# Second products of a transformer layer as seven half-size products per pair of token groups, on eight cores

### What is the reference?

```python
xn = _layernorm(x, axis=-1)
x = x + attention(xn, Wq, Wk, Wv, Wo) + ffn(xn)

def attention(x, Wq, Wk, Wv, Wo):
    Q, K, V = x @ Wq, x @ Wk, x @ Wv
    logits = einsum('bqd,bkd->bqk', Q, K) * d_k ** (-0.5)
    attn = softmax(where(causal, -inf, logits), axis=-1)
    return einsum('bqk,bkd->bqd', attn, V) @ Wo

def ffn(x):
    hidden = x @ W1 + b1
    imag = w_imag * sin(theta + hidden * 0.1)
    quantum_phase = cos(theta) * w_real + sin(theta) * w_imag
    return relu(hidden + quantum_phase * imag * 0.1) @ W2 + b2
```

### What was edited?

Groups 0 to 3 keep their form, but from unit 64 on the ReLUs run on ScalarE. Groups 4 to 15 are taken as six pairs of 512 tokens. A first product is eight matmuls of 512 columns over both groups of a pair (two slots), and its sine, hidden sum and ReLU are 512 wide. The second product of a pair is treated as a 2 x 2 block product: rows are the two groups, the inner dimension is the two halves of the hidden features, columns are the two halves of D. It is computed by seven block products instead of eight, each of 16 chunks times two token tiles of 512 columns, from sums and differences of activations (VectorE, bf16) and of W2 blocks. The weight combinations are built once by VectorE in slots 68 to 125, written to DRAM, and loaded again for each pair in blocks of 512 KB through a ring of five places in SBUF, where W2 lay; twelve blocks of the last pair go to where W1 lay. VectorE adds or subtracts each finished product to one or two quarters of the output. The attention's output product (Wo) is taken into four of the seven. Chunks of the seven products ("items", two matmuls each) are dealt out at 1.8 a slot as their inputs become ready, and no number of them depends on where the exponentials stand.

```diff
+G0 = 4
+NSUP = (NG - G0) // 2
+HALF = NCF // 2
+S0 = G0 * NCF
+NW = S0 + NSUP * NCF
+SEND = S0 + 2 * NCF * NSUP
+NRING = 5
+STAGED_AT = 68
+KEPT_AT = 104
...
-UNITS += [(g, c) for g in range(2, NG) for c in range(NCF)]
+UNITS += [(g, c) for g in range(2, G0) for c in range(NCF)]
...
-    return 4 <= u < RELU_ACT and u % 2 == 0
-
-
-ACT_RELUS = [u for u in range(NU) if on_act(u)]
+    return (4 <= u < RELU_ACT and u % 2 == 0) or u >= 64
...
+CHAINS = (3, 6, 4, 2, 5, 7, 1)
+PIPE = {(s, m): (7 * s + j) % 2 for s in range(NSUP) for j, m in enumerate(CHAINS)}
+OUT_OF = {3: ((0, 1, 1), (1, 1, 1)), 6: ((1, 1, 1),), 4: ((1, 0, 1), (0, 0, 1)),
+          2: ((1, 0, 1), (1, 1, -1)), 5: ((0, 1, 1), (0, 0, -1)), 7: ((0, 0, 1),),
+          1: ((1, 1, 1), (0, 0, 1))}
+LAST_OF = {m: "o" if m in (6, 2, 5, 7) else HALF - 1 for m in CHAINS}
+SUM_OF = {6: ("21", "11", -1), 2: ("21", "22", 1), 5: ("11", "12", 1), 7: ("12", "22", -1),
+          1: ("11", "22", 1)}
+LHS_OF = {3: "11", 4: "22", 6: "z6", 2: "21", 5: "z5", 7: "12", 1: "11"}
...
+def products(s):
+
+    both = (0, 1)
+    chain = lambda m: [(s, m, c, both) for c in range(HALF)] + (
+        [(s, m, "o", both)] if LAST_OF[m] == "o" else [])
+    if s == 0:
+        order = [(s, m, c, both) for c in range(HALF) for m in (3, 6)] + [(s, 6, "o", both)]
+    else:
+        order = chain(3) + chain(6)
+    order += [(s, 4, c, both) for c in range(5)]
+    for c in range(HALF - 5):
+        order += [(s, 2, c, both), (s, 4, c + 5, both)]
+    order += chain(2)[HALF - 5:] + chain(5) + chain(7)
+    if s < NSUP - 1:
+        return order + chain(1)
+    return order + [(s, 1, c, (t,)) for t in both for c in range(HALF)]
...
+def ready(s, m, c):
+
+    if c == "o":
+        return start_of(s, 0) + (36 if m in (6, 2) else 8)
+    if m == 3:
+        return start_of(s, c) + 6
+    if m == 4:
+        return start_of(s, HALF + c) + 6
+    return start_of(s, (0 if m == 6 else HALF) + c // 2 * 2 + 1) + 8
...
+def items_in_time():
+    order = [item for s in range(NSUP) for item in products(s)]
+    at, acc, nxt, slot, empty = {}, 0.0, 0, S0, {}
+
+    def may_go(s, m, c, tiles):
+        j = 7 * s + CHAINS.index(m)
+        return ready(s, m, c) <= slot and (c != 0 or empty.get(j - 2, 0) <= slot)
+
+    while nxt < len(order):
+        acc = min(acc + (1.8 if slot < SEND else 4.0), 7.0)
+        while acc >= 1 and nxt < len(order) and may_go(*order[nxt]):
+            at.setdefault(slot, []).append(order[nxt])
+            s, m, c, _ = order[nxt]
+            if c == LAST_OF[m]:
+                empty[7 * s + CHAINS.index(m)] = slot + len(OUT_OF[m]) + 1
+            nxt += 1
+            acc -= 1
+        slot += 1
+    return at
...
+def blocks_of_weights():
+
+    first, last = {}, {}
+    for n, (slot, (s, m, c, _)) in enumerate(ITEM_LIST):
+        if c != "o":
+            first.setdefault((s, m, c // 4), slot)
+            last[s, m, c // 4] = (slot, n + 1)
+    ring = [b for b in first if not (b[0] == NSUP - 1 and b[1] in LATE)]
+    place = {b: (i % NRING, i // NRING + 1) for i, b in enumerate(ring)}
+    at = {}
+    for i, b in enumerate(ring):
+        if i < NRING:
+            at.setdefault(118 + 2 * i, []).append((b, None))
+        else:
+            slot, n = last[ring[i - NRING]]
+            at.setdefault(slot + 1, []).append((b, n))
+    return place, at
...
+    ws = dram("ws", [7 * 4 * 128, 4 * 512], BF16, kind="Internal")
...
+            def first_wide(w, half):
+                s, c = divmod(w - S0, NCF)
+                if half == 0:
+                    if c == 0:
+                        wait_tokens(G0 + 2 * s + 1)
+                    e.wait_ge(s_u, w - 1)
+                for k in range(4 * half, 4 * half + 4):
+                    mm = e.matmul(
+                        psW[w % 2][:], w1_block(c, k), xs[s % 2][:, :, k, :],
+                        start=(k == 0), stop=(k == NCD - 1), skip_group_check=True)
+                if half == 1:
+                    mm.then_inc(s_first, 1)
...
+            def product(s, m, c, tiles):
+                if c == "o":
+                    g = G0 + 2 * s + (m in (6, 2))
+                    e.wait_ge(s_o, 2 * g + 2)
+                    if m in (6, 7):
+                        e.wait_ge(s_wos, 1)
+                    lhs = o_of(g)
+                    rhs = {6: WoS_sb, 7: WoS_sb, 2: Wo_sb[:, 0:512], 5: Wo_sb[:, 512:D]}[m]
+                else:
+                    if m == 3:
+                        e.wait_ge(s_relu_act, RELU_NO[S0 + NCF * s + c])
+                    elif m == 4:
+                        e.wait_ge(s_relu_act, RELU_NO[S0 + NCF * s + HALF + c])
+                    elif c % 2 == 0:
+                        e.wait_ge(s_zsum, SUM_NO[s, m, c // 2])
+                    if s == NSUP - 1 and m in LATE:
+                        if c == 0:
+                            e.wait_ge(l_tail[m], 16 * 4)
+                    elif c % 4 == 0:
+                        i, turn = RING_PLACE[s, m, c // 4]
+                        e.wait_ge(l_ring[i], 16 * turn)
+                    at = c % 2 * 256
+                    lhs = granule(s, LHS_OF[m], c // 2)[:, at:at + 256]
+                    rhs = weights_of(s, m, c)
+                for t in tiles:
+                    if c == 0:
+                        bank_left(s, m, t)
+                    mm = e.matmul(psO[2 * PIPE[s, m] + t][:], lhs[:, t * 128:(t + 1) * 128], rhs,
+                                  start=(c == 0), stop=(c == LAST_OF[m]), skip_group_check=True)
+                mm.then_inc(s_item, 1)
...
+            def hidden_wide(w):
+                c = (w - S0) % NCF
+                e.wait_ge(s_sin, w + 1)
+                e.wait_ge(s_relu_act, RELU_NO[max(w - 2, S0 - 1)])
+                if w == S0 + 1:
+                    left_w2(e, U2_COL // D)
+                e.scalar_tensor_tensor(
+                    u2_wide[w % 2], ss_wide[w % 2], Rp_sb[:, c:c + 1], psW[w % 2][:],
+                    ALU.mult, ALU.add).then_inc(s_u, 1)
...
+            def build(m, c):
+
+                block = lambda r, h: W2_sb[:, (HALF * r + c) * D + h * 512:
+                                           (HALF * r + c) * D + (h + 1) * 512]
+                n = BUILD_NO[m, c] - 1
+                if m == 4:
+                    e.wait_ge(l_w2[PIECE_OF[c]], 16)
+                    e.wait_ge(l_w2[PIECE_OF[HALF + c]], 16)
+                if m in (3, 1):
+                    e.wait_ge(s_second, TURN_DONE[TURN_CALL[NU - NCF + c]])
+                    e.wait_ge(s_build, BUILD_NO[7, c])
+                    e.wait_ge(l_plain, 16 * 8)
+                    out_block = block(0, 1) if m == 3 else block(0, 0)
+                else:
+                    if n >= NSTAGE:
+                        e.wait_ge(l_stage[n % NSTAGE], 16 * (n // NSTAGE))
+                    out_block = staged(n)
+                x, y, op = {3: ((0, 1), (1, 1), ALU.subtract), 4: ((1, 0), (0, 0), ALU.subtract),
+                            6: ((0, 0), (0, 1), ALU.add), 7: ((1, 0), (1, 1), ALU.add),
+                            1: ((0, 0), (1, 1), ALU.add)}[m]
+                e.tensor_tensor(out_block, block(*x), block(*y), op).then_inc(s_build, 1)
...
+            def combine(s, m, b):
+                x, y, sign = SUM_OF[m]
+                e.wait_ge(s_relu_act, RELU_NO[S0 + NCF * s + (0 if m == 6 else HALF) + 2 * b + 1])
+                if m in (6, 5):
+                    granule_given(e, s, LHS_OF[m], b)
+                else:
+                    e.wait_ge(s_zsum, SUM_NO[s, {2: 6, 7: 5, 1: 5}[m], b])
+                if m == 1:
+                    e.wait_ge(s_item, ITEM_NO[s, 4, 2 * b + 1])
+                e.tensor_tensor(granule(s, LHS_OF[m], b), granule(s, x, b), granule(s, y, b),
+                                ALU.add if sign > 0 else ALU.subtract).then_inc(s_zsum, 1)
...
+            def add_out(s, m, t, r, h, sign):
+                key = (s, m, t, r, h, sign)
+                mine = OUTS_OF[s, t, r, h]
+                before = mine.index(key)
+                e.wait_ge(s_item, TILE_NO[s, m, LAST_OF[m], t][0])
+                if before:
+                    e.wait_ge(s_evict, OUT_NO[mine[before - 1]])
+                else:
+                    e.wait_ge(l_rb[r][h], 32 * (s + 1))
+                cols = X[R_X[2 * r + t]][:, h * 512:(h + 1) * 512]
+                e.tensor_tensor(cols, cols, psO[2 * PIPE[s, m] + t][:],
+                                ALU.add if sign > 0 else ALU.subtract).then_inc(s_evict, 1)
...
+            def sines_wide(w):
+                c = (w - S0) % NCF
+                e.wait_ge(s_first, w + 1)
+                e.wait_ge(s_u, max(w - 1, S0))
+                if w == S0 + 1:
+                    left_w2(e, SS_COL // D)
+                e.activation(ss_wide[w % 2], psW[w % 2][:], AF.Sin, scale=0.1,
+                             bias=ph_sb[:, c:c + 1]).then_inc(s_sin, 1)
+
+            def relu_wide(w):
+                s, c = divmod(w - S0, NCF)
```

(205 more changed lines are left out.)

173 lines of the change are left out of this document (145 added, 28 removed).

### Where does the old version spend its time?

One profiled execution on the slowest core, in us unless ns is written; L12 is line 12 of the kernel. 1 busy time (PEld: TensorE's weight loads), 2 busy tenths in 40 slices (PEclk: granted clock), 3 DMA queues, 4 the chain that ended last, 5 costly groups with the idle time before them and its releaser, 6 DMA issues.

```text
span 1018.8 us, 22472 instructions; the slowest of 8 cores (1014.1 to 1018.8 us)
## 1 busy us (share of the span) xinstructions
PE 999.6 (98%) x7341; PEld 686.2 (67%) x7341; DVE 617.1 (61%) x1585; ACT 395.4 (39%) x740; POOL 77.8 (8%) x122
## 2 busy tenths in 40 slices
PE   7999999999999999999999999999999999999998
PEld 6666566676676766667666676766667676676765
DVE  4667666656666566665565665665566656655544
ACT  2334542434444344443334443334443534434221
POOL 5700010000001000000000000000000100000000
PEclk9999999999999999999999999999999999999999
DMA  8999952522415334253422316232342532414321
GB/s 171 170 177 177 170 96 104 117 77 74 91 64 129 88 90 72 76 121 94 97 68 84 78 63 121 81 103 43 115 84 77 129 88 63 100 42 103 105 42 42
DMA packets 89664, 98.94 MB, mean 97 GB/s; under 512 B 62032, under 2 KB 62160, under 8 KB 89552
## 3 DMA queue, kind: packets, MB, share of 16 engines
q1 hardware_dynamic: 76448, 61.82, 21.9%
q0 software_dynamic: 12384, 34.61, 21.3%
q10 hardware_dynamic: 720, 1.08, 0.3%
HBM read 84.02 MB, written 16.78 MB: 99 GB/s over the span
## 4 chain that ended last, share of the span: by engine, by line
PE 89%; DMA 5%; DVE 2%; issue 1%; POOL 1%; ACT 1%; SPq 0%; DVEq 0%; ACTq 0%; POOLq 0%
PE psO L619 41%; PE psW L506 41%; DMA W_sb<-w 4%; PE psA L518 3%; PE psA L573 1%; PE psA L544 1%; PE psA L528 1%; PE psO L597 1%; DMA X<-x 1%; DVE X L774 1%; POOL W_sb L943 1%; DVE u L705 0%; POOL W_sb L935 0%; ACT ss L846 0%; DVE bn L664 0%
## 5 line engine op out<-in xcount | busy, mean ns | idle before, releaser
L506 PE MATMUL psW<-xn,W_sb 128*128 128x256 bf16 x4048 | 518.3, 273 | 7.3 <-DVE u L705 4.8
L619 PE MATMUL psO<-W_sb,rb 128*128 128x512 bf16 x2048 | 506.3, 380 | 4.1 <-DMA W_sb<-w 3.5
L506 PEld LDWEIGHTS psW<-xn,W_sb 128*128 128x128 bf16 x4048 | 393.5, 98 | 139.5 <-issue 12.6
L846 ACT ACTIVATE ss<-psW,ph_sb 128x256 bf16<-128x256 f32 x506 | 236.2, 473 | 568.5 <-PE psW L506 565.1
L705 DVE SCALAR_TENSOR_TENSOR u<-ss,Rp_sb,psW 128x256 f32<-128x256 bf16 x506 | 242.1, 479 | 274.4 <-ACT ss L846 273.2
L619 PEld LDWEIGHTS psO<-W_sb,rb 128*128 128x128 bf16 x2048 | 199.7, 98 | 173.4 <-issue 7.9
L694 DVE TENSOR_SCALAR rb<-u,fp_sb 128x256 bf16<-128x256 f32 x506 | 178.1, 352 | 62.8 <-DVE u L705 58.4
L949 POOL TENSOR_TENSOR rs<-rs,fp_sb 128x1 f32<-128x1 f32 x32 | 19.8, 618 | 583.0 <-DVE rs L668 583.0
L774 DVE TENSOR_TENSOR X<-psO,X 128x512 f32<-128x512 f32 x96 | 60.4, 683 | 4.7 <-PE psO L619 4.6
L956 POOL DMA_DIRECT2D X<-b2rep x32 | 28.8, 898 | 300.3 <-DMA X<-x 285.0
L724 DVE TENSOR_SCALAR_CACHE_REDUCE lg<-psA 128x512 f32<-128x512 f32 (+2 forms) x74 | 43.9, 593 | 0.1
(11 more groups left out here) (66 smaller groups left out, 275.7 us busy)
## 6 DMA issues: line engine op xcount, KB each, us to landing
X<-x SPq DMA_DIRECT2D x56, 512.0 KB, 4.6
X<-b2rep POOLq DMA_DIRECT2D x32, 512.0 KB, 5.8
out<-X SPq DMA_DIRECT2D x64, 256.0 KB, 2.2
W_sb<-w POOLq DMA_DIRECT2D x40, 256.0 KB, 30.6
W_sb<-w POOLq DMA_DIRECT2D x12, 512.0 KB, 74.6
X<-x ACTq DMA_DIRECT2D x4, 256.0 KB, 8.2
X<-x SPq DMA_DIRECT2D x4, 256.0 KB, 8.0
Wqkv_sb<-wqkv POOLq DMA_DIRECT2D x1, 768.0 KB, 25.6
```

Of the source, the lines that this page charges most:

```text
L506: mm = e.matmul(bank[:, 0:GT], w1_block(c, k), xn[g % 3][:, k * GT:(k + 1) * GT], start=(k == 0), stop=(k == NCD - 1), skip_group_check=True)
L619: mm = e.matmul(psO[i][:], rb[RB_OF[u]][:, tt * 128:(tt + 1) * 128], W2_sb[:, c * D + h * 512:c * D + (h + 1) * 512], start=begins and u = ...
L846: e.activation(sines_of_unit(u), bank_of_unit(u)[:, 0:GT], AF.Sin, scale=0.1, bias=ph_sb[:, c:c + 1]).then_inc(s_sin, 1)
```

### How long did it take before?

| | before |
|---|---|
| time, median of 3 runs | 1018.16 us (1017.93 to 1019.26) |
| profiled execution, its own time | 1020.36 us |
| its span, slowest of 8 cores | 1018.8 us |
| TensorE matmul busy | 999.6 us, 98% |
| TensorE weight loads busy | 686.2 us, 67% |
| VectorE busy | 617.1 us, 61% |
| ScalarE busy | 395.4 us, 39% |
| moved by DMA | 98.94 MB |
| TensorE in the chain that ended last | 89% |

### What was predicted before the run?

The prediction took TensorE to bound the kernel, busy for all of 767 to 890 us at 2.4 GHz. It summed 1018.2 - 41.8 + 16 = 992 us, range 977 to 1014, with a chance of 0.86 for faster.

### Faster or slower?

The kernel now needs 6.8% more time.

The changed kernel takes 1096.51 us (median of 4 runs, 1084.29 to 1111.09) against 1018.21 us, and the ratio is 1.068 with a 95% interval of 1.063 to 1.073: slower, where 992 us had been forecast. Two of its four runs (1111.09 and 1100.95 us) count as slow and lift the median; the ratio leaves them out and stands for about 1087 us.

A forecast was written before the change was run, and what follows sets the result against it.

The forecast's parts named there:

- 24 output additions of 0.68 us a pair: On VectorE, which loses its ReLUs and gains sums and these additions: claimed to stay under TensorE's time, with no term in the sum.
- weight loads, late blocks and the longer end: 3 us: DMA term: some 15 MB per pair more of weight loads beside 90 GB/s, late blocks and a longer end, 3 us lost.
- The saving: On TensorE, second products per pair of groups fall from 256 to 224 at 0.217 us each: 41.8 us less.
- The exponentials: ScalarE is shut for sines during each: 0 to 0.5 us lost at each of 24, 6 us, plus 3 us in the first pair.
- the rival: 28 exponentials each leave TensorE idle for 2.0 us, 56 us, giving 1032 us; chance of a slower kernel 0.11.
- 6 + 3 us: Exponential losses: 6 us over 24 exponentials, and 3 us for stalls in the first pair, which has few products to deal out.
- Groups 2 and 3: There ReLUs move to ScalarE and second products must wait behind four exponentials: 4 us lost.

### Why was the prediction wrong?

**The main cause.** The change reuses one set of output buffers for every pair, and the quarter that a pair finishes last is the one that the next pair adds to first. Between the two stand a store, a load and a bias DMA, and the bias is issued one slot ahead of the add. At four of the five starts GpSimd, which issues it, stood at a step of the layer norm until then, though the load of the quarter had landed 0.9 to 4.3 us before. VectorE, which works in order, waits there with the hidden sums behind it, and TensorE, with both banks of first products full, stops: 7.9, 4.1, 7.7, 4.0 and 10.1 us at the five starts of pairs two to six on the slowest core, each with a stretch at the 1.2 GHz level (a granted clock of 0.74 to 0.81 over the 15 to 20 us around the last four). With the same work and only that first product's adds put 6 slots later, the time fell from 1.068 to 1.035 (1.027 to 1.042) of the kernel before, 34 us. With the bias left out for the pairs it fell to 1.015 (1.012 to 1.018), 54 us of the 69 by which the change made the kernel slower.

**The step that failed** is that the 24 output additions of 0.68 us a pair were put at nothing, because VectorE's busy time stays under TensorE's. It did (601.8 us). But the additions wait for a DMA, and no term of the sum had that wait: VectorE sat idle for 36.5 us at them, and TensorE stopped behind it for 33.8 us. The one term for DMA, "weight loads, late blocks and the longer end: 3 us", went by the mean rate and took no account of what must land before which instruction. The slots of the store, load, bias and first add of a quarter all follow from the tables of the diff, and the profile before gave 5.8 us for a bias DMA against some 1.9 us for a slot (64 slots in 121.9 us): that a wait would come could have been read blind.

**The saving was right.** 192 matmuls of 0.217 us are 41.8 us. With the bias left out, the busy time of TensorE was 968.1 us against 999.6, and 41.8 us less than 999.6 would be 957.8; the 10 us between go with a granted clock of 0.94 to 0.99 from 163 to 887 us, where the kernel before had 1.00. In the changed kernel the same difference is 24.3 us.

**The traffic cost through the same waits.** The forecast set 15 MB of reloads a pair beside 90 GB/s and took almost nothing for it. With 15/16 of each reload left out the ratio fell from 1.068 to 1.041, 27 us: the bias landed in 6.0 us instead of 9.7, and TensorE no longer waited on transposed probabilities (2.7 and 5.0 us in the changed kernel). But all five waits on the bias stayed, 24.0 us of them, so traffic lengthened the wait and did not make it. Nor did the reloads cost anything visible by themselves: with all of them in place and only the bias left out, no wait of TensorE on a reload or a transpose is left behind the first pair (with the adds put later and the bias kept, one of 9.4 us on a transpose was), and the time (1036.03 us) is that of the kernel with small reloads and later adds (1036.34 us). The Trainium skill, in "DMA: Bandwidth & Descriptors", section "Issuing engines are not separate DMA queues", says that the transfers of all issuing engines share 16 DMA engines and interleave. The runs agree: cutting only loads that SyncE issues made GpSimd's bias DMA 3.7 us shorter.

**The exponentials were right, and the rival fell.** The strongest way to a slower kernel was put as 2.0 us of idle TensorE at each of 28 exponentials, 1032 us. The kernel was slower, but not in that way. The gaps behind exponentials in the pairs' part were 1.3, 2.2 and 2.4 us in the first pair, which has few products to deal out, and 0.3 to 0.6 us at seven later ones, 8.7 us in all; the forecast had 6 + 3 us. That the sum fits is partly luck: the first pair cost 5.9 us where 3 had been forecast, the rest 2.8 where 6 had. Two larger gaps of the first pair are not of an exponential: 5.0 us near 344 us, where VectorE waited 8.0 us for a DMA transpose of normalised tokens, and 3.8 us near 370 us, where a product waited for its bank. These are two gaps behind exponentials, in the first pair and later (a first product, L787, waits for VectorE's hidden sum, L1062):

```profile
333.28 1.02 PE L787 MATMUL psW<-stack,W_sb 128*128 128x512 bf16 x4 [2.19 <-DVE stack L1062]
...
435.95 1.02 PE L787 MATMUL psW<-stack,W_sb 128*128 128x512 bf16 x4 [0.29 <-DVE stack L1062]
```

**Groups 2 and 3 were under-priced.** The forecast gave 4 us to the ReLUs that move to ScalarE. The 64 slots from 67 to 131 took 121.9 us before, 136.6 us in the changed kernel and 144.5 us with the bias left out, 15 to 23 us more. The largest gap, 7.4 us in the changed kernel, is not a ReLU: SyncE's queue was issuing the eight stores of plain W2 blocks for 9.5 us, the stores of the combinations stood behind them, and VectorE waited 9.1 us for a staging place with a hidden sum behind it. That is the same pattern as the main cause. This is read from the traces and tried by no run, and how the rest of the 15 to 23 us divides stays open; it is part of why the kernel stayed at 1.015 without the bias and did not come to 0.974, as the forecast had it. Another part is 11.2 us in which products waited for a bank that VectorE had not yet added to the output. In all, with the bias left out, TensorE was not busy for 61.1 us against 19.2 before: 15.8 in those 64 slots, 11.2 in the 105.5 us behind them, which are mostly the first pair, and 18.5 from there to the end.

### What carries over to other kernels?

When a change puts new waits into the program of an engine that works in order, list for each what must have landed and how many slots ahead it is issued, and set that beside the landing times of the profile; the sum of busy time says nothing about it. Look first at buffers that are recycled: what is finished last should not be what is needed first. Look also at what stands ahead of the DMA's issue in the issuing engine's program: here GpSimd's wait for VectorE held back the bias that VectorE then waited for. No run tried issuing it earlier. A wait that stops TensorE is to be priced with the slower stretch behind it, here some 24 us on top of 81 us not busy.

### What did the runs show of the hardware?

The bias DMA, which adds into SBUF from GpSimd's queue, took 9.7 to 11.8 us for 256 KB in the changed kernel, longer than a plain reload of 512 KB beside it (5.1 us), and its median was still 6.0 us when most of the traffic was gone. How much of that is the adding is not shown, since the bias DMAs are issued in twos and fours: at the starts of pairs two to five the quickest of four landed after 4.1 to 4.6 us and the slowest after 10.4 to 15.1.

TensorE's clock stood at 1.00 in the middle of the kernel before (2.4 GHz). In the changed kernel it fell to its 1.2 GHz level behind a gap of 1.84 us (553 us), and did not behind one of 2.29 us (677 us). In these two windows it is the third value from the end:

```profile
core 4: us, PE busy (x) PEld busy (x) DVE busy (x) ACT busy (x) POOL busy (x), PEclk, DMA share, GB/s
553.00:557.00 4.00, 3.55 (x9) 1.29 (x10) 4.00 (x9) 0.00 (x0) 0.00 (x0) 0.60 0.06 23
...
677.00:681.00 4.00, 3.18 (x15) 1.40 (x16) 4.00 (x8) 0.00 (x0) 0.00 (x0) 1.00 0.40 152
```
